# Two tiles read by 128-byte pieces and turned by VectorE, the opening reordered, the last tile completed by columns

## The edit

The tiles T1 - 2 and T1 - 1 of layer 1 (`TURNED`) no longer go through TensorE's transposes. SyncE reads them once more from memory into `q_t[0]`, by pieces of 32 floats, VectorE turns them into `dT`, ScalarE copies `dT` to `d_hi` and VectorE subtracts from `dT`. The first load waits for the last `a_gating` (`ag_ps`), the second for the first turn (`tr1_ok`). Some subtractions (`lo_tile1`, `shared_lo`) change places with products for the taps and with completions of tiles, and `b_gating` runs two at a time. In the opening the loads, the mask and weight steps and the product quarters of the first two tiles have another order, with quarters cut in halves. For the last tile of layer 2 the additions to two of the three column groups are issued ahead of the third group's matmuls.

```diff
-        UNITS = ["w0", "t0", "w1", "t1", "w2", "w3", "w4", "w5", "w6", "w7"] + [f"t{t}" for t in range(2, T1)]
+        UNITS = ["t0", "w0", "w1", "t1", "w2", "w3", "w4", "w5", "w6", "w7"] + [f"t{t}" for t in range(2, T1 - 2)]
+
+        TURNED = (T1 - 2, T1 - 1)
...
+
+            def turned_load(t):
+                i0 = TURNED.index(t)
+                if i0 == 0:
+
+                    sp.wait_ge(ag_ps, KC)
+                else:
+                    sp.wait_ge(tr1_ok, i0)
+                for i in range(4):
+                    sp.dma_start(q_t[0][32 * i:32 * (i + 1), :, :].rearrange("r q (c a) -> r q c a", a=32),
+                                 rows1(t).rearrange("(r q) (c i a) -> r q c i a", q=NQR, i=4, a=32)[:, :, :, i, :])\
+                      .then_inc(q1_in, 16)
 
...
 
             def store_last(t):
 
-                own0 = PAIR * pair_of(t)
-                sp.wait_ge(rest_ok, t - T1 + 1)
-                sp.dma_start(out[t - T1 - NTXT, 0:H, 0:own0], h_t[BUF[t]][:, 0:own0]).then_inc(h_out[BUF[t]], 16)
+                sp.wait_ge(rest_ok, 1)
+                sp.dma_start(out[t - T1 - NTXT, 0:H, PAIR:D], h_t[BUF[t]][:, PAIR:D]).then_inc(h_out[BUF[t]], 16)
                 sp.wait_ge(acc_free, t + 1)
-                sp.dma_start(out[t - T1 - NTXT, 0:H, own0:D], h_t[BUF[t]][:, own0:D]).then_inc(h_out[BUF[t]], 16)
+                sp.dma_start(out[t - T1 - NTXT, 0:H, 0:PAIR], h_t[BUF[t]][:, 0:PAIR]).then_inc(h_out[BUF[t]], 16)
...
             sp.dma_start(par[:, 1, N:XW], log_dt.rearrange("(h o) -> h o", o=1)).then_inc(par_in, 16)
+            nat1(0)
             load_m(0)
+            load_m(1)
             load_w(0)
-            load_m(1)
             load_w(1)
+            load_m(2)
+            load_m(3)
+            nat1(1)
+            load_w(2)
+            load_w(3)
+            load_m(4)
+            load_m(5)
+            load_w(4)
+            load_w(5)
+            load_m(6)
+            nat1(2)
+            sp.dma_start(x_nat[:, :, :, :], x.rearrange("c h n z -> h c n z")).then_inc(x_in, 16)
+            load_m(7)
             sp.dma_start(b_nat[:, :, :], B).then_inc(b_in, 16)
-            load_m(2)
-            load_w(2)
-            nat1(0)
-            load_m(3)
-            load_w(3)
-            nat1(1)
-            load_m(4)
-            for i in range(4, KC):
-                if i + 1 < KC:
-                    load_m(i + 1)
-                load_w(i)
-            sp.dma_start(x_nat[:, :, :, :], x.rearrange("c h n z -> h c n z")).then_inc(x_in, 16)
-            nat1(2)
+            load_w(6)
+            load_w(7)
...
+                if g == T1 - 4:
+                    turned_load(T1 - 2)
+                if g == T1 - 3:
+                    turned_load(T1 - 1)
...
 
+            def hi_turned(t):
+                act.wait_ge(gemm_ok, t - 1)
+                act.wait_ge(tr1_ok, TURNED.index(t) + 1)
+                S.activation(d_hi[t % 2][:, :, :], dT[:, :, :], ACT.Copy).then_inc(hi1_ok, 1)
...
                 if g == T1 - 4:
                     shared_hi()
+                    stats(g - 1)
                 if g == T1 - 3:
                     b_out(0)
                 if g == T1 - 2:
+                    hi_turned(g + 1)
                     up_hi(0)
                     up_hi(1)
...
-                if g + 1 < T1:
+                if g + 1 < T1 - 2:
                     hi_tile1(g + 1)
+                elif g + 1 == T1 - 2:
+                    hi_turned(g + 1)
                 if g == EARLY:
                     for q in TAPS[g]:
...
                     dve.wait_ge(lo_ok, t - T1)
+                else:
+                    dve.wait_ge(lo1_ok, len(TURNED))
                 dve.wait_ge(q_in[t % 2], 64 * ((t - T1) // 2 + 1))
                 V.transpose(dT[:, :, :].rearrange("p j (r q) -> p q j r", q=NQR),
                             q_t[t % 2][:, :, :].rearrange("p q (k j) -> p q j k", j=KC)).then_inc(tr_ok, 1)
+
...
+            def turned(t):
+                i0 = TURNED.index(t)
+                if i0:
+                    dve.wait_ge(lo1_ok, i0)
+                dve.wait_ge(q1_in, 64 * (i0 + 1))
+                V.transpose(dT[:, :, :].rearrange("p c (r q) -> p q c r", q=NQR),
+                            q_t[0][:, :, :].rearrange("p q (c a) -> p q c a", a=32)).then_inc(tr1_ok, 1)
+
+            def lo_turned(t):
+                i0 = TURNED.index(t)
+                dve.wait_ge(hi1_ok, i0 + 1)
+                V.tensor_tensor(d_lo[t % 2][:, :, :], dT[:, :, :], d_hi[t % 2][:, :, :].bitcast(F32), ALU.subtract)\
+                 .then_inc(lo1_ok, 1)
 
...
                     if blocks[0] % QB == 0:
                         tables(blocks[0] // QB)
-                        factors(blocks[0])
                         refine(g - 1)
                         lo_tile1(g + 1)
-                        sums(blocks[0])
+                        build(blocks[0])
                     elif len(blocks) == 2:
 
...
                         lo_tile1(g + 1)
                         build(blocks[1])
                     else:
-                        if blocks[0] % QB == 1:
+                        if blocks[0] % QB == 1 or g == 14:
                             refine(g - 1)
-                        build(blocks[0])
-                        if blocks[0] % QB != 1:
+                        factors(blocks[0])
+                        if g == 14:
+                            lo_tile1(g + 1)
+                        sums(blocks[0])
+                        if blocks[0] % QB != 1 and g != 14:
                             refine(g - 1)
                         if g in TURNS:
                             raw_turns(TURNS[g])
-                        lo_tile1(g + 1)
+                        if g != 14:
+                            lo_tile1(g + 1)
                         if g in TURNS:
                             turns(TURNS[g])
                 elif g < T1 - 2:
+                    if g == T1 - 4:
+                        shared_lo()
                     refine(g - 1)
...
                     V.tensor_copy(a_perm[1], a_nat[:, 1, :].rearrange("p (k j) -> p j k", j=KC)).then_inc(aperm_ok, 1)
                 if g == T1 - 4:
-                    shared_lo()
                     lo_tile1(g + 1)
                     shared_lo2()
...
                 if g == T1 - 3:
-                    lo_tile1(g + 1)
+                    turned(g + 1)
+                    lo_turned(g + 1)
                     dve.wait_ge(w2_in, 64)
                     for j in range(5):
                         split_fold(j)
+                        if j == 2:
+                            turned(g + 2)
                 if g == T1 - 2:
                     for n in range(3):
                         split_fold(5 + n)
                         if n == 0:
+                            lo_turned(g + 1)
                             refine(g - 1)
                         up_lo(n)
                     newton(T1)
...
                  .then_inc(own, 1)
                 V.tensor_tensor(h[:, two0:two0 + 2 * PAIR], acc[t % 2][:, HALF:D], h[:, two0:two0 + 2 * PAIR], ALU.add)
-                V.tensor_tensor(h[:, lone0:lone0 + PAIR], tp[t % 2][:, 0:PAIR], h[:, lone0:lone0 + PAIR], ALU.add)\
-                 .then_inc(rest_ok, 1)
+                lone = lambda: V.tensor_tensor(h[:, lone0:lone0 + PAIR], tp[t % 2][:, 0:PAIR], h[:, lone0:lone0 + PAIR], ALU.add)
+                last = t == TILES - 1
+                if not last:
+                    lone()
                 dve.wait_ge(own, n_own[0])
                 V.tensor_tensor(h[:, own0:own0 + PAIR], side[units_of(t)[0] % 2][:, PAIR:2 * PAIR], h[:, own0:own0 + PAIR],
-                                ALU.add).then_inc(acc_free, 1)
+                                ALU.add).then_inc(rest_ok if last else acc_free, 1)
+                if last:
+
+                    dve.wait_ge(gemm_ok, t + 2)
+                    lone().then_inc(acc_free, 1)
 
             for g in range(T1, TILES + 1):
...
             def begin(t):
-                if t < T1:
+                if t in TURNED:
+                    pe.wait_ge(lo1_ok, TURNED.index(t) + 1)
...
 
-            def quarter(t, p):
-
-                pe.wait_ge(t_lo, 2 * unit("w", 2 * p + 1) + 2)
+            def quarter(t, p, chunks=range(KC)):
+
+                pe.wait_ge(t_lo, 2 * max(unit("t", t), unit("w", 2 * p + 1)) + 2)
+                if t == 1 and p == 0:
+                    pe.wait_ge(k_ev, 1)
+                if p == 2:
+
+                    pe.wait_ge(mask_ok, KC - 1 + t)
                 cols = slice(2 * P * p, 2 * P * (p + 1))
-                for k in range(KC):
+                for k in chunks:
                     ins = split_mm(acc[t][:, cols], d_hi[t][:, k, :], d_lo[t][:, k, :], w1_hi[:, k, cols], w1_lo[:, k, cols],
...
                     elif g == T1 - 3:
                         b_transposes(k)
-                        if k == 0:
-                            tile_transposes(g + 1)
                         if k >= 3:
```

(115 more changed lines are left out.)

## What the kernel has to compute

```python
h = s4d_kernel(log_dt, x, B, inv_A_real, A_imag, 1024)   # (16, 128, 1024): 2 Re(sum over 64 modes of C' V)
h = concatenate([h, txt], axis=1)                        # (16, 160, 1024), float32
h = h + layernorm(h) @ (attn_weight * element_mask).T    # 1024 x 1024, mask of 32 x 32 blocks, from attn_mask
y = layernorm(h)
h = h + y @ ffn_kernel + bias + lora(y)                  # A_eff, B_eff gated by `gate`, plus a shared pair, rank 32
```

## Baseline

| what | before |
|---|---|
| median of 3 runs | 589.99 us (589.84 to 590.18) |
| profiled execution, own time | 588.61 us |
| its span | 586.5 us |
| PE busy | 561.8 us (96%) |
| DVE busy | 392.9 us (67%) |
| ACT busy | 302.0 us (51%) |
| granted TensorE clock | 1.00 |
| `dT<-q_t`, VectorE's turn of one tile, mean | 2302 ns |
| `d_hi<-dT` on ScalarE, one tile, mean | about 1.1 us |

### Its profile

How to read it: one execution, slowest core, us unless ns; L and a number is a source line. 1 busy time by engine, 2 the same in 40 slices (tenths; PEclk the granted TensorE clock), 3 DMA queues, 4 the chain that set the end, 5 groups by cost and what they waited for, 6 DMA issues and landing times.

```text
span 586.5 us, 8477 instructions
## 1 busy us (share of the span) xinstructions
PE 561.8 (96%) x3270; PEld 490.0 (84%) x3270; DVE 392.9 (67%) x618; ACT 302.0 (51%) x512; POOL 81.5 (14%) x140
## 2 busy tenths in 40 slices
PE   2999999899999999999999999999999999999996
PEld 2898788788888888787865889999999999999995
DVE  6985999899789889734367886454564545645322
ACT  2978347747537743464676975443444434444100
POOL 5883041041012112222100000000000000000000
PEclk9999999999999999999999999999999999999999
DMA  8850025162442339588515698745543355433301
GB/s 313 309 178 36 37 85 164 52 201 73 144 143 73 108 115 304 173 266 282 188 55 125 164 251 189 162 144 133 155 137 109 111 140 168 122 107 82 99 36 73
DMA packets 51141, 85.17 MB, mean 145 GB/s; under 512 B 5163, under 2 KB 36267, under 8 KB 50974
## 3 DMA queue, kind: packets, MB, share of 16 engines
q1 hardware_dynamic: 50414, 80.44, 45.6%
q0 software_dynamic: 688, 4.19, 2.2%
HBM read 42.67 MB, written 31.47 MB: 126 GB/s over the span
## 4 chain that ended last, share of the span: by engine, by line
PE 73%; DVE 14%; ACT 5%; DMA 4%; issue 2%; SPq 1%; DVEq 0%; ACTq 0%
PE acc L1415 18%; PE acc L1417 17%; PE acc L1416 17%; PE side L1440 4%; PE tp L1415 3%; PE tp L1416 3%; PE tp L1417 3%; DMA taps<-kst 2%; PE tp L1392 2%; DMA m_nat<-in_L_attn_mask_dram 1%; PE side L1509 1%; DVE d_lo L1005 1%; DVE w_lo L1005 1%; PE side L1532 1%; DMA q_t<-d_t 1%
## 5 line engine op out<-in xcount | busy, mean ns | idle before, releaser
L1415 PE MATMUL acc<-w_hi,d_hi 128*128 128x512 f32 (+3 forms) x672 | 248.3, 370 | 4.0 <-DVE d_lo L1005 3.0
L1417 PE MATMUL acc<-w_hi,d_lo 128*128 128x512 f32 (+3 forms) x672 | 241.4, 359 | 0.0
L1416 PE MATMUL acc<-w_lo,d_hi 128*128 128x512 f32 (+3 forms) x672 | 240.8, 358 | 0.0
L1415 PEld LDWEIGHTS acc<-w_hi,d_hi 128*128 128x128 f32 x672 | 126.7, 189 | 22.5 <-issue 6.5
L1417 PEld LDWEIGHTS acc<-w_hi,d_lo 128*128 128x128 f32 x672 | 126.4, 188 | 18.9
L1416 PEld LDWEIGHTS acc<-w_lo,d_hi 128*128 128x128 f32 x672 | 126.7, 189 | 9.9
L774 ACT ACTIVATE kst<-side 128x512 f32<-128x512 f32 x32 | 18.9, 596 | 64.8 <-PE side L1440 57.1
L610 POOL TENSOR_TENSOR ltmp<-c_im,lead 128x1024 f32<-128x1024 f32 x12 | 29.9, 2488 | 156.1 <-DVE left L1134 156.1
L1028 DVE STREAM_TRANSPOSE dT<-q_t 128x1024 f32<-128x1024 f32 x20 | 46.0, 2302 | 3.5 <-DMA q_t<-d_t 3.0
L1417 PE MATMUL tp<-w_hi,d_lo 128*128 128x256 f32 x160 | 45.0, 281 | 0.0
L1415 PE MATMUL tp<-w_hi,d_hi 128*128 128x256 f32 x160 | 45.0, 281 | 0.0
(11 more groups left out here) (200 smaller groups left out, 850.2 us busy)
## 6 DMA issues: line engine op xcount, KB each, us to landing
q_t<-d_t SPq DMA_DIRECT2D x80, 128.0 KB, 3.4
out_dram<-h_t SPq DMA_DIRECT2D x19, 512.0 KB, 3.8
taps<-kst SPq DMA_DIRECT2D x16, 512.0 KB, 4.2
h_t<-taps SPq DMA_DIRECT2D x16, 512.0 KB, 3.3
mid_x<-h_t SPq DMA_DIRECT2D x16, 512.0 KB, 4.7
h_t<-mid_x SPq DMA_DIRECT2D x16, 512.0 KB, 5.2
m_nat<-in_L_attn_mask_dram SPq DMA_DIRECT2D x8, 512.0 KB, 7.4
w_nat<-in_L_attn_weight_dram SPq DMA_DIRECT2D x8, 512.0 KB, 5.4
```

Source lines behind the costliest of these rows:

```text
L1415: mm(dst, l_hi, r_hi, start=start, stop=False)
L1416: mm(dst, l_hi, r_lo, start=False, stop=False)
L1417: return mm(dst, l_lo, r_hi, start=False, stop=stop)
```

## Timing with the edit

Change in run time: +1.0%.

| | before | after |
|---|---|---|
| median of four executions | 589.93 us (589.84 to 590.18) | 595.77 us (595.0 to 597.37) |
| after / before | | 1.0105, 95% interval 1.0089 to 1.0121 |
| profiled execution, own time | 588.61 us | 597.37 us |
| its span | 586.5 us | 595.5 us |
| PE busy | 561.8 us | 561.4 us |

The kernel became 1.05% slower, outside the forecast range. The profiled execution after is the slowest of its four, so its span overstates the medians' difference of 5.8 us; where the traces are compared, 9.0 us of span are to be explained. One execution, the profiled one of the run in which both tiles' steps were moved, ran at a clock of 0.855 throughout and took 620.35 us; the times leave it out.

What follows compares the result with a forecast made beforehand. The prediction took TensorE, busy 96% of the span, to bound the kernel nearly throughout. Savings of 7.8 us less a 5.6 us wait made it some 2.2 us faster: 587.8 us, range 583.3 to 592.5.

Steps and rivals of the forecast that it cites:

- A wait of 5.6 us behind the first load: Layer 1, tile 18: load lands about 289.2 us, ScalarE's b_tr copy comes late, TensorE stands 288.2 to about 293.8 us.
- What a wait costs: Whole kernel: work or waiting that TensorE sheds mostly comes off the end; 5.6 us of standing counted as 5.6.
- The second load lies between the folds and should just be in time: Layer 1, tile 19: its piecewise load should just be in time; no time was added for it.
- 2.6 of the 3.0 us of waits for d_lo come off: TensorE's waits near 116 and 245 us, 1.6 and 1.0 us, come off as subtractions go ahead of tap products or sums.
- 1.4 for bs_st: The subtraction for bs_st moves ahead of a tile completion, which takes off up to its 1.4 us.
- Transposes of the last two tiles, 1.8 us off: Layer 1, tiles 18 and 19: their transposes leave TensorE, 0.9 us each, 1.8 us off.
- Opening 0.7 us: Start of kernel: the new order shifts DMA and VectorE work without removing any; 0.7 us off.
- Tail 1.3 us: After the last matmul VectorE adds one 256-column block instead of a chain of about 1.7 us; 1.3 us off.
- a way to 592.9 us: First load lands near 292 us, second holds folds: 8 and 2 us standing, opening gives nothing; slower overall had chance 0.31.

Runs made afterwards that it cites:

- the first four runs: Changed kernel with both tiles back on TensorE, 586.14 us; turned tiles alone in kernel before, 598.4; changed kernel with tile 18's steps behind copies, 591.65, or 1 KB pieces, 596.36.

## Afterwards

### Why the prediction was wrong

The main cause of the slower kernel is the place of the two tiles that VectorE turns (18 and 19) in the program order of ScalarE and VectorE: both engines stand for them ahead of copies and additions that TensorE needs, and TensorE waits 5.7 and 4.2 us. With them given back to TensorE and all else as changed, the kernel took 586.14 us instead of 595.77; put alone into the kernel before, they made it 1.5% slower; and with both loads kept but turns, copies and subtractions moved behind work that TensorE needs, it took 586.68 us.

- **A wait of 5.6 us behind the first load: right.** The forecast had the load land at 289.2 us and TensorE stand 5.6 us for a b_tr copy. The load landed at 289.0 and TensorE stood 5.7. The wait comes from the order: with the same load and tile 18's steps behind the copies it vanished. The landing time itself came out right in part by luck. It was estimated from the number of pieces, four times that of a store that lands in 4.2 us; with an eighth of the pieces, of 1 KB each, it was still 6.9 us from the first issue to the turn, against 8.4.
- **What a wait costs: mis-sized.** The sum took each microsecond of waiting as one microsecond. Behind the first wait TensorE's clock was 0.50 until 296 us, which added 1.6 us to its 5.7, and it was 0.50 again from 318 to 320 us behind the other. Alone in the old kernel, the turned tiles caused waits of 3.6 and 3.8 us and cost 9.3 us by medians, although 1.8 us of transposes had left TensorE.
- **"The second load lies between the folds and should just be in time", so at no cost: failed.** The load was in time, and the turn at 301.6 us did not wait for it. But I did not follow the tile through the next two engines. ScalarE copies it behind the statistics of two tiles, at 311.0, and VectorE, standing for that copy, holds back the fold additions: 4.2 us of wait on TensorE. With tile 18 already behind the copies, moving these steps of tile 19 back too took the kernel from 591.65 to 586.68 us, 5.0 us.
- **2.6 of the 3.0 us of waits for d_lo come off, and 1.4 for bs_st, as their subtractions go ahead: failed about as much, and wrong in sign.** The waits for d_lo were 4.5 us after. These moves alone, in the kernel before, made it 2.2 us slower (0.31%, interval 0.11% to 0.51%) where 4.0 us faster was forecast. From 105 to 135 us VectorE has hardly a gap in the changed kernel, and TensorE, let go earlier at tile 6, waits 2.2 us for tile 7. At tile 10, where TensorE had not waited, the subtraction put first left VectorE idle for 5.7 us and made tile 11's late, another 2.2 us. I read a row of waits as money to be had without asking what VectorE would do next.
- **The wait for bs_st, 1.4 us off: about half.** It went, and one of 0.7 us for a w_raw copy stands there.
- **A wait that the sum did not have.** TensorE's wait for a subtraction of layer 2's weights (w_lo), soon after layer 2 begins, grew from 0.3 to 1.7 us. It is 1.5 us with the two tiles back on TensorE and 0.3 with the subtractions moved alone, so it comes with another part of the change. The gating matmuls for `b`, now run two at a time, are a candidate; no run tried them alone.
- **Transposes of the last two tiles, 1.8 us off: not seen in the time.** With both tiles' steps moved behind that work, the kernel with turned tiles stands at 0.9949 of before, and the one with TensorE's transposes at 0.9944, each within 0.002, where 1.8 us would be 0.003 the other way. What took the gain back is not shown.
- **Opening 0.7 us: more, 2.1 us,** by which TensorE is ahead at tile 5. **Tail 1.3 us: more, 2.0 us:** from the first addition behind the last matmul to the end it is 4.7 us before (581.78 to 586.5) and 2.7 after (592.76 to 595.5). Both are read from the two traces; no run has either alone.

So the opening and the tail gave 4.1 us where 2.0 were forecast, and the kernel without the turned tiles is 3.0 us faster than before. The forecast named a way to 592.9 us in which the second load holds the folds for 2 us. The folds were held for 4.2 us, by ScalarE's order and not by the load, and the clock was left out there too.

### What to carry to other kernels

A tile handed from one engine to others must be followed through every engine that handles it, step by step in program order: at each, ask what stands behind it that the bounding engine needs. Put a step that may wait behind such work, and not ahead of it for its own sake: if nobody waits for it, being first only makes its engine idle. Price a wait of some microseconds on TensorE higher than its length: here 5.7 us cost 7.3. And when a wait is to be removed by doing a step earlier, look at what that step pushes back: here the wait came up again one tile later.

### What was not expected of the hardware

- The two-level clock makes the same wait cost different amounts. Behind a wait of 2.2 us at tile 7 the clock fell to 0.50 in the changed kernel (130 to 132 us) and stayed at 1.00 with the subtractions moved alone; there it fell behind a wait of 2.2 us at tile 11 (190 to 192 us), where the changed kernel kept 1.00. The changed kernel's four times spread over 2.4 us; those of the kernel before spread over 0.3 us beside them and over 1.9 us beside the first four runs. Whether the clock behind such waits makes the spread is not shown.
- With pieces of 128 bytes instead of 1 KB a load of 512 KB was ready 1.6 us later after its first issue, and all of that lay in SyncE's issue of its four transfers (4.51 against 2.56 us). The Trainium skill (DMA: Bandwidth & Descriptors, Specifications) asks for 512 bytes or more for line rate. The runs show little of that: one transfer took 4.0 us from issue to landing with the small pieces and 3.8 with the large (medians of eight).
